# Perceiver block on one core: the cross-attention's scores as three products of split words, split by ScalarE and GpSimd

## The chip, the core and the metric

The kernel runs on one NeuronCore of a Trainium2 chip. A core has five engines with a queue each: TensorE (PE; its weight loads are listed as PEld), VectorE (DVE), ScalarE (ACT), GpSimd (POOL) and SyncE (SP), which here only issues DMAs. They meet through semaphores. All matmuls write to PSUM, eight banks of 128 partitions by 512 float32 words. The metric is the time of one launch in microseconds (us).

## The reference

Six residual steps run on latents `x` of 2 batches by 32 tokens by 512. The change touches one, the grouped-query cross-attention over 512 context rows per batch:

```python
B, Q, K, D = (1, 128, 6404, 512)      # sizes in force here: batch 2, Q 32, K 512, D 512
H, KVH, HD = (32, 8, 128)
q = (hidden_states @ Wq.T).reshape(bsz, q_len, H, HD).transpose(0, 2, 1, 3)
k = (cross_attention_states @ Wk.T).reshape(bsz, kv_len, KVH, HD).transpose(0, 2, 1, 3)
v = (cross_attention_states @ Wv.T).reshape(bsz, kv_len, KVH, HD).transpose(0, 2, 1, 3)
q = _rmsnorm(q, q_norm_w)
k = _rmsnorm(jnp.repeat(k, GROUPS, axis=1), k_norm_w)
scores = jnp.einsum('bhqd,bhkd->bhqk', q, k) * (1.0 / np.sqrt(HD)) + attention_mask
probs = jax.nn.softmax(scores, axis=-1)
out = jnp.einsum('bhqk,bhkd->bhqd', probs, v)
return out.transpose(0, 2, 1, 3).reshape(bsz, q_len, H * HD) @ Wo.T
```

Ahead of it stand a quantised cross-attention, a self-attention and a mixture-of-experts layer, behind it a thresholded self-attention and a gated linear layer; a layer norm goes before each.

## The kernel before

Every engine's program is written out by hand, in one straight order. Two things run interleaved on PE. The first is the main line of the six steps. The second is the key and value projection of the later cross-attention, which does not depend on the latents: 32 units of 12 matmuls (`fill`, L331), dealt out in pieces named in the list FILL. The piece "rest" ends with unit 30, the piece "last" is unit 31. These 12 matmuls are already of split words: a float32 word is written as an upper part, which ScalarE makes by copying to the type float32r, and a lower part, the difference, which VectorE makes (L703); upper by upper, upper by lower and lower by upper add up in PSUM. ScalarE copies each finished value unit from PSUM to V (L1041).

The cross-attention itself (L552 to L599 on PE) works in 16 units, one per key head and batch. Unit u has a 128 by 128 block of queries, 4 heads by 32 tokens (`qTx`), and a 128 by 512 block of keys (`kT`). For unit u these steps follow one another:

- PE, L575: the scores, one float32 matmul of 512 columns (the trace has two records for it). I call it S(u).
- DVE, L914: adds the mask and takes the row extreme ("pmax"), PSUM to SBUF.
- ACT, L1153: the exponential ("exp"), with its row sum.
- DVE, L921 and L922: reciprocal and scaling of the row ("pn").
- PE, L585: four transposes, T(u).
- ACT, L1162: copies them out of PSUM ("ptb").
- PE, L594: four products with V, PV(u). DVE copies the result out, L906.
- PE, L563: for each pair of units the output projection, 16 records, OH.

PE's order is S(k), T(k-2), PV(k-3), and OH behind PV in every even iteration from k = 6. So S(k) stands in front of everything else of its iteration. S(0) stands between the pieces "rest" and "last" of the projection. ScalarE's order is exp(u), ptb(u-2); VectorE's is pmax(u), reciprocal and pn(u-1), copy out of PV(u-4). The scores rotate over three PSUM banks, the other PSUM tiles over two. GpSimd has nothing to do in the 16 units; before them and behind them it makes the reciprocal roots of the norms.

Of the kernel before, what the change touches and what calls it, by code (L numbers as in the profile page):

```python
# [16 lines left out]
F32 = mybir.dt.float32  # L17
F32R = mybir.dt.float32r
BF16 = mybir.dt.bfloat16
ALU = mybir.AluOpType  # L20
ACT = mybir.ActivationFunctionType
AX_X = mybir.AxisListType.X

P = 128
B, S, D = 2, 32, 512
# [6 lines left out]
H, KVH, HD = 32, 8, 128  # L32
# [11 lines left out]
C_N = 450  # L44

FB_EB, FB_SB, FB_SB3, FB_N = 0, 2048, 2304, 2816
# [17 lines left out]
KUNITS = 16  # L64
# [19 lines left out]
silu_in silu_done h_ready hT_psum hT_ready  # L84
qsq_done qms_ready rq_ready qn_ready qnT_psum qTx_ready
kv_unit_done kraw_ready kms_ready kms_eps rk_ready kn_ready kT_psum kT_ready v_ready
sx_done pmax_ready pexp_done pn_ready ptx_psum ptx_ready ox_done otx_ready
lq_done lk_done lv_done lqk_sb vg_ready vg2_ready qd_psum kd_psum qd_ready kd_ready ls_done ls_shift le_done
at_ready lo_done lo_ready of_psum of_ready ly_done
xa_done ge_in ge_done xm_ready xmT_psum xmT_ready f_done fin_ready  # L90
# [3 lines left out]
def build(nc, x_d, cst_d, fb_d, rw_d, ctx_d, kv_d, items_d, mask_d, late_d, l1w_d, out_d):  # L94
    with ExitStack() as ctx:
        def sb(name, shape, dt=F32):
            return ctx.enter_context(nc.sbuf_tensor(name, shape, dt))

        s = {name: ctx.enter_context(nc.semaphore(name)) for name in SEMS}
# [7 lines left out]
        lastw = sb("lastw", [P, 8, SLOT])  # L107
        kT = sb("kT", [P, KVH, B, CTX])
        V = sb("V", [P, 2, TILES, 512])
        r1 = sb("r1", [P, FB_N])  # L110
        r2 = sb("r2", [P, 3072])
        x = sb("x", [T, D])
        xn = sb("xn", [T, D])
        xT = sb("xT", [P, KC, T])
        cst = sb("cst", [P, C_N])
        ksq = sb("ksq", [P, 512])
        kn = sb("kn", [P, 3, 512])
        nmask = kn[:, 2, :]
# [45 lines left out]
        qTx = r1[:, 0:2048].rearrange("p (g b n) -> p g b n", b=B, n=P)  # L164
# [11 lines left out]
        of = lastw[:, 5, 0:256].rearrange("p (i t) -> p i t", i=4)  # L176

        xm, xmT = lastw[0:T, 5, 256:320], lastw[0:T, 5, 320:384]

        SBANKS = (6, 0, 1)  # L180
        QBANKS, KBANKS = (3, 4, 5, 6), (7, 0, 1, 2)
# [23 lines left out]
        def bank(n):  # L205
            return ps[:, n, :]
# [100 lines left out]
        def _(pe):  # L307
# [69 lines left out]
            for kc in range(KC):  # L377
                mm = pe.transpose(xqTp[:, kc, :], xq[:, P * kc:P * kc + P], identb)
# [5 lines left out]
            for kc in range(KC):  # L384
                for b in range(B):
                    for n, row0, lhs in ((3, S * b, xqT[:, kc, S * b:S * b + S]), (4, T + S * b, onesb)):
                        mm = pe.matmul(ps[row0:row0 + S, n, :], lhs, q2[:, 4 * b + kc, :],
                                       start=(kc == 0), stop=(kc == KC - 1))
# [7 lines left out]
            for i, n in ((I_WK, 3), (I_WQ, 4)):  # L396
                item(i)
                w = slot(i).rearrange("p (k n) -> p k n", k=KC)
# [151 lines left out]


            NU = KVH * B  # L552
            pe.wait_ge(s["kT_ready"], KUNITS)
            pe.wait_ge(s["qTx_ready"], 8)

            def out_heads(g):
                i = I_XO + g
                item(i)
# [8 lines left out]

            for k in range(NU + 3):
                if k < NU:
                    g, b = k // B, k % B  # L570
                    if k >= 3:
                        pe.wait_ge(s["pmax_ready"], k - 2)
                    elif k:
                        pe.wait_ge(s["v_ready"], KUNITS - 2 + k)
                    pe.matmul(bank(SBANKS[k % 3]), qTx[:, g, b, :], kT[:, g, b, :],  # L575
                              start=True, stop=True).then_inc(s["sx_done"], 1)
                    if k == 0:
                        fill("last")
                u = k - 2
                if 0 <= u < NU:  # L580
                    pe.wait_ge(s["pn_ready"], u + 1)
                    if u >= 2:
                        pe.wait_ge(s["ptx_ready"], u - 1)
                    for j in range(4):
                        mm = pe.transpose(ps[:, (2, 5)[u % 2], P * j:P * j + P], pb[u % 3][:, P * j:P * j + P], ident)  # L585
                    mm.then_inc(s["ptx_psum"], 1)
                u = k - 3
                if 0 <= u < NU:
                    g, b = u // B, u % B
                    pe.wait_ge(s["ptx_ready"], u + 1)  # L590
                    if u >= 2:
                        pe.wait_ge(s["otx_ready"], u - 1)
                    for j in range(4):
                        mm = pe.matmul(ps[:, 3 + u % 2, 0:P], V[:, g // 4, 4 * b + j, HD * (g % 4):HD * (g % 4) + HD],  # L594
                                       ptb[u % 2][:, P * j:P * j + P], start=(j == 0), stop=(j == 3))
                    mm.then_inc(s["ox_done"], 1)
                if u >= 3 and u % 2 == 1:
                    out_heads(u // 2 - 1)
# [411 lines left out]
        def _(act):  # L1010
# [136 lines left out]
            evac("rest")  # L1147

            NU = KVH * B
            for u in range(NU + 2):  # L1150
                if u < NU:
                    act.wait_ge(s["pmax_ready"], u + 1)
                    act.activation(pb[u % 3], pb[u % 3], ACT.Exp, bias=pmx[:, u:u + 1], scale=-1.0,  # L1153
                                   accum_out=psm[:, u:u + 1]).then_inc(s["pexp_done"], 1)
                if u == 0:
                    evac("last")
                if u >= 2:
                    v = u - 2
                    act.wait_ge(s["ptx_psum"], v + 1)
                    if v >= 2:  # L1160
                        act.wait_ge(s["ox_done"], v - 1)
                    act.activation(ptb[v % 2], bank((2, 5)[v % 2]), ACT.Copy).then_inc(s["ptx_ready"], 1)  # L1162

            copy_xT(4)
            copy_qk(lambda out, src: act.activation(out, src, ACT.Copy), act, 0)
# [20 lines left out]
        @block.gpsimd  # L1186
        def _(pool):
            def evac(name):
                for u in ended(*FILL_TO[name]):
                    k = key_of(u)  # L1190
                    if k is not None:
                        pool.wait_ge(s["kms_ready"], k + 1)
                        pool.tensor_scalar(kms[k % 2], kms[k % 2], LN_EPS, None, ALU.add).then_inc(s["kms_eps"], 1)  # L1193
                        pool.wait_ge(s["kms_eps"], k + 1)
                        if k >= 2:
                            pool.wait_ge(s["kn_ready"], k - 1)
                        pool.tensor_tensor(rk[k % 2], kms[k % 2], nhalf, ALU.pow).then_inc(s["rk_ready"], 1)  # L1197

            def rsqrt_var(n):
                pool.wait_ge(s["var_ready"], n + 1)  # L1200
                pool.tensor_tensor(rstd, ve, nhalf[0:T, 0:1], ALU.pow).then_inc(s["rstd_ready"], 1)  # L1201

            pool.memset(vbd, 0.0).then_inc(s["vbd_zero"], 1)
            pool.wait_ge(s["const_ready"], 1)
            rsqrt_var(0)
            rsqrt_var(1)
            for name in ("mix", "ln1", "heads", "soft1", "pv1"):
                evac(name)
            rsqrt_var(2)
            for name in ("ln2", "route", "ffn1", "ffn2", "ffn3", "ffn4"):  # L1210
                evac(name)
            rsqrt_var(3)
            evac("ln3")
            for m in range(4):
                pool.wait_ge(s["qms_ready"], m + 1)
                pool.tensor_tensor(kms_q(m), kms_q(m), nhalf, ALU.pow).then_inc(s["rq_ready"], 1)
            evac("q0")
            evac("rest")
            evac("last")
            rsqrt_var(4)  # L1220
            rsqrt_var(5)

# [83 lines left out]
```

## Time and profile before

| | us |
|---|---|
| three runs | 264.18, 261.75, 264.03; median 264.03 |
| the profiled execution | 264.18 |
| span of its trace | 262.3 |
| PE busy | 246.6 (94%) |
| DVE busy | 113.5 (43%) |
| ACT busy | 108.7 (41%) |
| POOL busy | 29.5 (11%) |

The span is from the first to the last instruction in the trace; 1.9 us lie around it. Matmuls are pipelined and their ends are modelled, so start-to-start distances are the better measure for PE. The chain that ended last follows the last instruction back to what released it, step by step; in it the overlap of neighbours has been taken out. "Idle before" is what an engine waited ahead of a row, with the engine that ended the wait.

### The profile page before, as it was taken

The numbers are of one execution on the slowest core, as the hardware profiler recorded it, in microseconds if no ns is written. First come the engines' busy times: TensorE is split into PE (matmuls) and PEld (weight loads), VectorE is DVE, ScalarE is ACT, GpSimd is POOL, SyncE is SP. The second block draws the span as 40 slices with busy tenths as digits, with TensorE's granted clock in tenths as the row PEclk, the third lists the DMA queues.
The fourth block names the chain that finished last, engine by engine and source line by source line (L and its number), as shares of the span: only waits on it lengthen the run. The fifth ranks groups of instructions, "written<-read, shape, count | busy, mean of one in ns | idle before, by whom it ended". The sixth has DMA issues, their size and how long they took to land.

```text
span 262.3 us, 4537 instructions
## 1 busy us (share of the span) xinstructions
PE 246.6 (94%) x1802; PEld 165.7 (63%) x1806; DVE 113.5 (43%) x322; ACT 108.7 (41%) x292; POOL 29.5 (11%) x47
## 2 busy tenths in 40 slices
PE   7889999999998999599999999999999999999693
PEld 3667798877343657133788888757666667465551
DVE  2788843672842305323423210055444441356454
ACT  4688103846242136413597732255333340033000
POOL 1000000243010012113133310000000000100010
PEclk9999999999999999689999999999999999997798
DMA  6999939549689999089940001049974000000000
GB/s 177 348 410 422 413 97 356 240 148 395 186 355 431 422 417 407 25 297 364 422 201 2 0 1 40 2 162 422 432 296 160 31 2 0 2 1 2 5 0 20
DMA packets 9093, 53.25 MB, mean 203 GB/s; under 512 B 1200, under 2 KB 1456, under 8 KB 3184
## 3 DMA queue, kind: packets, MB, share of 16 engines
q1 hardware_dynamic: 9072, 52.97, 52.2%
q8 instruction: 14, 0.23, 0.4%
q14 instruction: 7, 0.06, 0.1%
HBM read 52.83 MB, written 0.13 MB: 202 GB/s over the span
## 4 chain that ended last, share of the span: by engine, by line
PE 80%; DMA 6%; DVE 5%; ACT 4%; issue 1%; SPq 1%; DVEq 0%; POOL 0%; ACTq 0%; POOLq 0%
PE ps L331 30%; PE ps L542 6%; PE ps L594 6%; PE ps L563 6%; PE ps L575 5%; PE ps L362 4%; PE ps L455 3%; DMA ring<-in_items 3%; PE ps L401 3%; PE ps L505 3%; PE ps L585 3%; DMA kT<-in_kv 3%; PE ps L340 2%; PE ps L346 1%; PE ps L615 1%
## 5 line engine op out<-in xcount | busy, mean ns | idle before, releaser
L331 PE MATMUL ps<-wsp,cts 128*128 128x512 f32 x384 | 95.4, 399 | 1.3 <-DVE wsp L703 1.3
L331 PEld LDWEIGHTS ps<-wsp,cts 128*128 128x128 f32 x384 | 70.0, 188 | 18.9 <-issue 2.5
L914 DVE CUSTOM_DVE_ANT_0 r<-ps,kn 128x512 f32<-128x512 f32 x16 | 11.1, 691 | 31.9 <-PE ps L575 31.9
L693 DVE TENSOR_SCALAR kn<-kn,sc 128x128 f32<-128x128 f32 x64 | 13.9, 280 | 22.2 <-POOL sc L1197 22.2
L1153 ACT ACTIVATE r<-r,sc 128x512 f32<-128x512 f32 x16 | 11.6, 723 | 24.3 <-DVE sc L914 24.3
L542 PE MATMUL ps<-ring,xT 128*64 128x512 f32 x64 | 17.2, 693 | 3.0 <-ACT xT L1057 3.0
L1036 ACT ACTIVATE ksq<-kn 128x128 f32<-128x128 f32 x64 | 19.0, 298 | 0.5
L1201 POOL TENSOR_TENSOR sc<-sc 64x1 f32<-64x1 f32 x6 | 3.6, 608 | 133.1 <-DVE sc L722 99.8
L1041 ACT ACTIVATE V<-ps 128x512 f32<-128x512 f32 x16 | 9.5, 596 | 19.8 <-PE ps L331 19.7
L594 PE MATMUL ps<-r,V 128*128 128x128 f32 x128 | 17.0, 277 | 0.1
L1197 POOL TENSOR_TENSOR sc<-sc 128x4 f32<-128x4 f32 x16 | 16.7, 1043 | 1.3
L575 PE MATMUL ps<-kT,r 128*128 128x512 f32 x32 | 16.8, 612 | 0.0
L594 PEld LDWEIGHTS ps<-r,V 128*128 128x128 f32 x128 | 15.5, 192 | 0.5 <-ACT r L1162 0.5
L455 PE MATMUL ps<-ring,xT 128*64 128x512 f32 x64 | 14.8, 598 | 0.7 <-DMA ring<-in_items 0.7
L563 PE MATMUL ps<-ring,lastw 128*64 128x256 f32 x128 | 15.4, 385 | 0.0
L1028 ACT ACTIVATE kn<-ps 128x512 f32<-128x512 f32 x16 | 9.5, 593 | 9.2 <-PE ps L331 9.1
L585 PEld LDWEIGHTS ps<-cst,r 128*128 128x128 f32 x64 | 7.8, 141 | 8.8 <-issue 5.3
L542 PEld LDWEIGHTS ps<-ring,xT 128*64 128x64 f32 x64 | 5.0, 158 | 13.1 <-issue 9.9
L1019 ACT ACTIVATE kT<-ps 128x512 f32<-128x512 f32 x16 | 9.5, 592 | 9.0 <-PE ps L340 9.0
L1193 POOL TENSOR_SCALAR sc<-sc 128x4 f32<-128x4 f32 x16 | 4.0, 248 | 71.5 <-ACT ksq L1036 70.6
L1036 ACT ACTIVATION_READ_ACCUMULATOR ksq<-kn 128x1 f32 x64 | 12.0, 187 | 0.0
L563 PEld LDWEIGHTS ps<-ring,lastw 128*64 128x64 f32 x128 | 8.6, 136 | 4.5
(197 smaller groups left out, 302.8 us busy)
## 6 DMA issues: line engine op xcount, KB each, us to landing
ring<-in_items SPq DMA_DIRECT2D x34, 1024.0 KB, 8.8
lastw<-in_l1w SPq DMA_DIRECT2D x5, 1024.0 KB, 9.1
kT<-in_kv SPq DMA_DIRECT2D x12, 256.0 KB, 6.1
V<-in_ctx SPq DMA_DIRECT2D x2, 1024.0 KB, 9.7
kT<-in_kv SPq DMA_DIRECT2D x2, 1024.0 KB, 10.1
lastw<-in_late SPq DMA_DIRECT2D x1, 1416.0 KB, 15.7
r<-in_fb SPq DMA_DIRECT2D x1, 1408.0 KB, 5.7
V<-in_kv SPq DMA_DIRECT2D x1, 1024.0 KB, 9.8
```

Of the source, the lines that this page charges most:

```text
L331: mm = pe.matmul(bank(u % 2), a, w, start=(kc == 0 and q == 0), stop=(kc == KC - 1 and q == 2))
L455: mm = pe.matmul(ps[T * h:T * h + T, n, :], xT[:, 2 * a + k, :], w[:, k, h, :], start=(a == 0 and k == 0), stop=(a == 1 and k == 1))
L542: mm = pe.matmul(ps[T * h:T * h + T, (3, 4, 6, 7)[m], :], xT[:, 2 * a + k, :], w[:, k, h, :], start=(a == 0 and k == 0), stop=(a == 1 and ...
L563: mm = pe.matmul(halves(7)[h], otx[:, GH * g + j, :], w[:, j, 256 * h:256 * h + 256], start=(g == 0 and j == 0), stop=(g == KVH - 1 and j ...
L575: pe.matmul(bank(SBANKS[k % 3]), qTx[:, g, b, :], kT[:, g, b, :], start=True, stop=True).then_inc(s["sx_done"], 1)
L585: mm = pe.transpose(ps[:, (2, 5)[u % 2], P * j:P * j + P], pb[u % 3][:, P * j:P * j + P], ident)
L594: mm = pe.matmul(ps[:, 3 + u % 2, 0:P], V[:, g // 4, 4 * b + j, HD * (g % 4):HD * (g % 4) + HD], ptb[u % 2][:, P * j:P * j + P], start=(j ...
L693: ins = dve.tensor_scalar(cols, cols, rk[v % 2][:, g:g + 1], None, ALU.mult)
L914: dve.tensor_tensor_reduce(pb[u % 3], bank(SBANKS[u % 3]), nmask, 1.0, 3.0e38, ALU.add, ALU.min, pmx[:, u:u + 1]).then_inc(s["pmax_ready"], 1)
L1036: ins = act.activation(ksq[:, head], kn[:, k % 3, head], ACT.Square, scale=float(HD ** -0.5), accum_out=kms[k % 2][:, g:g + 1])
L1153: act.activation(pb[u % 3], pb[u % 3], ACT.Exp, bias=pmx[:, u:u + 1], scale=-1.0, accum_out=psm[:, u:u + 1]).then_inc(s["pexp_done"], 1)
L1197: pool.tensor_tensor(rk[k % 2], kms[k % 2], nhalf, ALU.pow).then_inc(s["rk_ready"], 1)
```

## The change

The scores of a unit are now three products of split words in float32r, summed in the same PSUM bank: upper queries by upper keys, upper by lower, lower by upper. A new function `high(u)` on ScalarE copies the keys (128 by 512) and the queries (128 by 128) of unit u to the upper tiles; GpSimd subtracts these from the originals and writes the lower tiles, keys first. There are two sets of tiles, so unit u uses the set of unit u-2, and `high(u)` waits until S(u-2) is done. PE waits ahead of S(k) for both tiles of both kinds. The two waits that stood once ahead of the 16 units on PE (all keys, all queries) now stand once on ScalarE. `high(0)` and `high(1)` run on ScalarE ahead of its loop; `high(u+2)` stands at the end of iteration u, behind exp(u) and ptb(u-2), and in iteration 0 behind the copy of value unit 31. The new tiles lie over memory that is free by then (the projection's key tiles, squares, a part of the biases); `cst` moves to another address.

```diff
+        khi, klo = [spl[:, 7 + i, :] for i in range(2)], [spl[:, 4 + i, :] for i in range(2)]
+        qhi, qlo = [spl[:, 6, P * i:P * i + P] for i in range(2)], [spl[:, 6, P * i:P * i + P] for i in (2, 3)]
...
             NU = KVH * B
-            pe.wait_ge(s["kT_ready"], KUNITS)
-            pe.wait_ge(s["qTx_ready"], 8)
-
...
-                    g, b = k // B, k % B
...
-                    pe.matmul(bank(SBANKS[k % 3]), qTx[:, g, b, :], kT[:, g, b, :],
-                              start=True, stop=True).then_inc(s["sx_done"], 1)
+                    pe.wait_ge(s["sh_ready"], 2 * k + 2)
+                    pe.wait_ge(s["sl_ready"], 2 * k + 2)
+                    for q, (a, w) in enumerate(((qhi, khi), (qhi, klo), (qlo, khi))):
+                        mm = pe.matmul(bank(SBANKS[k % 3]), a[k % 2], w[k % 2], start=(q == 0), stop=(q == 2))
+                    mm.then_inc(s["sx_done"], 1)
...
+            def high(u):
+
+                if u >= 2:
+                    act.wait_ge(s["sx_done"], u - 1)
+                act.activation(khi[u % 2], kT[:, u // B, u % B, :], ACT.Copy).then_inc(s["sh_ready"], 1)
+                act.activation(qhi[u % 2], qTx[:, u // B, u % B, :], ACT.Copy).then_inc(s["sh_ready"], 1)
+
+            act.wait_ge(s["kT_ready"], KUNITS)
+            act.wait_ge(s["qTx_ready"], 8)
+            for u in range(2):
+                high(u)
             for u in range(NU + 2):
...
+                if u + 2 < NU:
+                    high(u + 2)
...
+            for u in range(KVH * B):
+                pool.wait_ge(s["sh_ready"], 2 * u + 2)
+                pool.tensor_tensor(klo[u % 2], kT[:, u // B, u % B, :], khi[u % 2].bitcast(F32), ALU.subtract)\
+                    .then_inc(s["sl_ready"], 1)
+                pool.tensor_tensor(qlo[u % 2], qTx[:, u // B, u % B, :], qhi[u % 2].bitcast(F32), ALU.subtract)\
+                    .then_inc(s["sl_ready"], 1)
```

PE's program around S(0), where the projection's last two pieces meet the first scores; L331 is a projection matmul, L575 the scores. Before:

```order
L331 MATMUL ps<-wsp,cts 128x512 x11
L575 MATMUL ps<-kT,r 128x512 [waits qTx_ready,kT_ready]
L331 MATMUL ps<-wsp,cts 128x512 [waits v_ready]
L331 MATMUL ps<-wsp,cts 128x512 x11
L575 MATMUL ps<-kT,r 128x512 [waits v_ready] x2
L585 MATMUL ps<-cst,r 128x128 [waits pn_ready]
L585 MATMUL ps<-cst,r 128x128 x3
L575 MATMUL ps<-kT,r 128x512 [waits pmax_ready]
```

The same place in the changed kernel, where every line number is a few higher (L338 is the projection, L581 the scores, L591 the transposes):

```order
L338 MATMUL ps<-wsp,cts 128x512 x11
L581 MATMUL ps<-spl 128x512 [waits sl_ready,sh_ready]
L581 MATMUL ps<-spl 128x512 x2
L338 MATMUL ps<-wsp,cts 128x512 [waits v_ready]
L338 MATMUL ps<-wsp,cts 128x512 x11
L581 MATMUL ps<-spl 128x512 [waits sl_ready,sh_ready,v_ready]
L581 MATMUL ps<-spl 128x512 x2
L581 MATMUL ps<-spl 128x512 [waits sl_ready,sh_ready,v_ready]
L581 MATMUL ps<-spl 128x512 x2
L591 MATMUL ps<-cst,r 128x128 [waits pn_ready]
L591 MATMUL ps<-cst,r 128x128 x3
L581 MATMUL ps<-spl 128x512 [waits sl_ready,sh_ready,pmax_ready]
```

PE's order has not moved; each scores matmul has become three, and each first one waits for the split tiles.

ScalarE's program at the same place, from the copies of value units 26 to 30 on; L1041 is such a copy, L1153 exp, L1162 ptb. Before:

```order
L1041 ACTIVATE V<-ps 128x512 [waits kv_unit_done] x5
L1153 ACTIVATE r,sc<-r,sc 128x512 [waits pmax_ready]
L1041 ACTIVATE V<-ps 128x512 [waits kv_unit_done]
L1153 ACTIVATE r,sc<-r,sc 128x512 [waits pmax_ready] x2
L1162 ACTIVATE r<-ps 128x512 [waits ptx_psum]
L1153 ACTIVATE r,sc<-r,sc 128x512 [waits pmax_ready]
```

In the changed kernel (L1047 is the value copy, L1161 and L1162 are the upper keys and queries, L1171 exp, L1180 ptb):

```order
L1047 ACTIVATE V<-ps 128x512 [waits kv_unit_done] x5
L1161 ACTIVATE spl<-kT 128x512 [waits qTx_ready,kT_ready]
L1162 ACTIVATE spl<-r 128x128
L1161 ACTIVATE spl<-kT 128x512
L1162 ACTIVATE spl<-r 128x128
L1171 ACTIVATE r,sc<-r,sc 128x512 [waits pmax_ready]
L1047 ACTIVATE V<-ps 128x512 [waits kv_unit_done]
L1161 ACTIVATE spl<-kT 128x512 [waits sx_done]
L1162 ACTIVATE spl<-r 128x128
L1171 ACTIVATE r,sc<-r,sc 128x512 [waits pmax_ready]
L1161 ACTIVATE spl<-kT 128x512 [waits sx_done]
L1162 ACTIVATE spl<-r 128x128
```

The first upper tiles stand behind the copy of value unit 30, those of unit 2 behind the copy of value unit 31, and from then on each pair stands behind an exponential. GpSimd gets 32 subtractions (L1242 keys, L1244 queries) behind its last norm of the keys; of each pair the first waits for both upper tiles:

```order
L1217 TENSOR_TENSOR sc<-sc 128x4 [waits kn_ready,kms_eps]
L1242 TENSOR_TENSOR spl<-kT,spl 128x512 [waits sh_ready]
L1244 TENSOR_TENSOR spl<-r,spl 128x128
L1242 TENSOR_TENSOR spl<-kT,spl 128x512 [waits sh_ready]
L1244 TENSOR_TENSOR spl<-r,spl 128x128
```

VectorE's and SyncE's programs are the same as before.

## Rows read from the trace of the kernel before

**Rows 1.** Busy time by stage: window, its length, busy us (instructions), clock, DMA

```profile
core 0: us, PE busy (x) PEld busy (x) DVE busy (x) ACT busy (x) POOL busy (x), PEclk, DMA share, GB/s
...
169.50:182.50 13.00, 12.56 (x65) 8.45 (x64) 6.96 (x23) 6.96 (x16) 0.00 (x0) 1.00 0.66 258
182.50:215.00 32.50, 32.44 (x223) 22.29 (x221) 14.83 (x52) 13.21 (x32) 0.00 (x0) 1.00 0.51 201
```

**Rows 2.** Chain that ended last, in order of time: start us, us, what

```profile
164.99 4.31 PE ps L331 x19
169.29 0.86 PE ps L575 x2
170.15 2.77 PE ps L331 x12
172.92 0.87 PE ps L575 x2
...
180.46 0.86 PE ps L575 x2
...
182.65 0.86 PE ps L575 x2
...
186.72 1.06 PE ps L575 x2
...
191.29 1.88 PE ps L563 x16
193.17 1.06 PE ps L575 x2
```

**Rows 3.** Timeline from S(0) to S(1): start us, us, instructions [idle before]

```profile
169.33 0.60 ACT L1041 ACTIVATE V<-ps 128x512 f32<-128x512 f32 x1 [2.12 <-PE ps L331]
...
172.54 0.41 PEld L575 LDWEIGHTS ps<-kT,r 128*128 128x128 f32 x2
172.76 0.59 PE L575 MATMUL ps<-kT,r 128*128 128x512 f32 x1
...
172.96 0.60 ACT L1041 ACTIVATE V<-ps 128x512 f32<-128x512 f32 x1 [1.07 <-PE ps L331]
```

**Rows 4.** Timeline of one unit in the even stage

```profile
188.94 1.02 PE L575 MATMUL ps<-kT,r 128*128 128x512 f32 x2
...
190.00 0.69 DVE L914 CUSTOM_DVE_ANT_0 r<-ps,kn 128x512 f32<-128x512 f32 x1 [0.69 <-PE ps L575]
...
190.74 0.72 ACT L1153 ACTIVATE r<-r,sc 128x512 f32<-128x512 f32 x1 [0.89 <-DVE sc L914]
190.81 0.48 DVE L922 TENSOR_SCALAR r<-r,sc 128x512 f32<-128x512 f32 x1
...
191.46 0.58 ACT L1162 ACTIVATE r<-ps 128x512 f32<-128x512 f32 x1
```

**Rows 5.** ACT's groups by shape: xcount | busy us, mean ns of one | idle before

```profile
L1036 ACT ACTIVATE ksq<-kn 128x128 f32<-128x128 f32 x64 | 19.0, 298 | 0.5
...
L1052 ACT ACTIVATE wsp<-kT 128x512 fp32r<-128x512 f32 x4 | 2.5, 631 | 1.4 <-DMA kT<-in_kv 1.4
```

**Rows 6.** DVE's groups by shape

```profile
L703 DVE TENSOR_TENSOR wsp<-kT,wsp 128x512 fp32r<-128x512 f32 x4 | 2.7, 692 | 1.3 <-ACT wsp L1052 1.3
...
L871 DVE TENSOR_TENSOR r<-r 128x128 f32<-128x128 f32 x1 | 0.3, 292 | 0.2 <-ACT r L1114 0.2
```

**Rows 7.** POOL's groups by shape

```profile
L1203 POOL MEMSET r<- 128x1024 f32 x1 | 1.0, 952 | 0.3 <-POOLq L1295 0.3
```

**Rows 8.** Windows of one us around a pause of PE

```profile
106.00:107.00 1.00, 0.00 (x0) 0.00 (x0) 0.00 (x0) 1.00 (x1) 0.92 (x2) 0.85 0.08 33
107.00:108.00 1.00, 0.14 (x2) 0.14 (x4) 0.42 (x1) 0.81 (x2) 0.18 (x1) 0.50 0.00 0
...
113.00:114.00 1.00, 1.00 (x6) 0.38 (x4) 0.00 (x0) 0.00 (x0) 0.00 (x0) 0.74 0.60 213
```

**Rows 9.** Timeline of PE behind that pause

```profile
107.86 9.88 PE L542 MATMUL ps<-ring,xT 128*64 128x512 f32 x32 [2.99 <-ACT xT L1057]
...
118.33 3.65 PE L542 MATMUL ps<-ring,xT 128*64 128x512 f32 x16
```

More of the change, by code:

```diff
@@ L86 @@
 kv_unit_done kraw_ready kms_ready kms_eps rk_ready kn_ready kT_psum kT_ready v_ready
-sx_done pmax_ready pexp_done pn_ready ptx_psum ptx_ready ox_done otx_ready
+sh_ready sl_ready sx_done pmax_ready pexp_done pn_ready ptx_psum ptx_ready ox_done otx_ready
 lq_done lk_done lv_done lqk_sb vg_ready vg2_ready qd_psum kd_psum qd_ready kd_ready ls_done ls_shift le_done
@@ L109, in build @@
         V = sb("V", [P, 2, TILES, 512])
-        r1 = sb("r1", [P, FB_N])
         r2 = sb("r2", [P, 3072])
@@ L113, in build @@
         xn = sb("xn", [T, D])
+        cst = sb("cst", [P, C_N])
+        with nc.sbuf_tensor("spl", [P, 9, 512], F32R) as spl:
+            pass
+        r1 = sb("r1", [P, FB_N])
         xT = sb("xT", [P, KC, T])
-        cst = sb("cst", [P, C_N])
         ksq = sb("ksq", [P, 512])
```

## The prediction

> **What bounds the kernel now.** I read the page first: PE is busy 94% of the span. Then the windows by stage: in the 32.5 us of the even stretch of the cross-attention PE is busy 32.44 us, while ACT is busy 13.21, DVE 14.83 and POOL not at all [rows 1]. The chain in order of time says the same: from unit 30 of the projection to the last unit it is PE's matmuls nearly end to end. S(0) starts at 169.29 right behind "rest", "last" follows and ends at 172.92. A unit without an output projection takes 182.65 - 180.46 = 2.19 us; a pair with one takes 193.17 - 186.72 = 6.45 us [rows 2]. So PE's own work sets the pace, and fewer cycles on PE are worth their full length, so long as nobody else has to be waited for. The timelines show who else there is: where each value copy ends, and when pmax, exp and ptb of a unit run [rows 3, 4].
>
> **What PE saves.** A scores matmul costs 0.86 us on the chain, 1.06 behind an output projection [rows 2]. Three float32r products of the same 512 columns cost what L331's cost: 4.31 / 19 = 0.227 each and 2.77 / 12 = 0.231 [rows 2], so 0.68. The saving is 0.18 us a unit, 2.9 for 16, if the 0.2 extra behind OH stays (I keep it: it is a switch of weights that three products need too). A pair would fall from 6.45 to 6.09, a unit without OH from 2.19 to 2.01.
>
> **What the split costs.** The upper keys are like L1052's copy to float32r of the same shape, 0.63; the upper queries like a 128 by 128 activation, 0.30 [rows 5]. Back to back I count 0.9 for the pair. Between "rest" and "last" it stands on the path; in the units ACT has the room (13.21 busy of 32.5 [rows 1], and 10 pairs more are 9).
> The subtraction on POOL isn't in this trace. The cheapest neighbour is the same subtraction on DVE, 0.69 and 0.29, together 0.98 [rows 6]. The other bound comes from POOL's memset: 1024 words in 0.95 us, 0.93 ns a word written [rows 7]; with two operands read and one written, three such streams one behind the other would be 1.43 and 0.36, and with some 0.25 us to start each, 2.3 for the pair. I take two streams: 0.95 + 0.24, plus 0.25 each, rounded down to 1.65 for the pair. It lies in the middle, since a two-operand loop on a slower engine is nearer to POOL's own row than to DVE's.
> The Trainium skill (GPSIMD Engine Reference, section "Elementwise — side-by-side cycle accounting") gives a float32 add of 2048 words on GpSimd as 4497 ns, nearly twice VectorE's. By it the pair would be an estimated 1.4 us and a start-up, the sum below some 0.5 us less. No row here shows it.
>
> **Term 1, the start.** S(0) used to follow "rest" at once. Now PE stops, with "last" queued behind S(0). ACT's copy of unit 30 runs from 169.33 to 169.93 [rows 3]; high(0) lasts until 170.8; POOL until 172.5; from weight load to matmul PE needs 0.22 (172.54 to 172.76 [rows 3]), so S(0) starts at 172.7, and PE has stood 3.4 us. Less the 0.18 saved, "last" ends 3.2 us later, at 176.1. **+3.2.**
>
> **Term 2, the first units.** Count from the end of "last", X. ACT copies unit 31 (X + 0.64), then makes high(2) (1.54), POOL subtracts (3.2), S(2) starts at X + 3.4. The old one stood right behind S(1), at X + 0.87. From here one unit hangs on the one two before it, because high(u+2) is queued behind exp(u) and ptb(u-2). The loop from S(u) to S(u+2), by [rows 4]: S start to pmax 1.06 less 0.18 = 0.88; to exp 0.74; to ptb 0.72; ptb 0.57; high 0.9; POOL 1.65; hand-offs and weight load 0.25. Together 5.7 us for two units. Before S(6) no output projection stands in PE's program, so PE alone would need 2 x 2.01 = 4.0. S(4) is at X + 9.1 and S(6) at X + 14.8; before, S(6) was at 182.65 - 172.92 = X + 9.73 [rows 2]. **+5.1.**
>
> **Term 3, the even stage.** With OH in each pair PE needs 6.09, more than 5.7: the split hides and PE saves its 0.18 in each of the ten units from S(6) on. **-1.8.**
>
> **Term 4, the clock.** The trace has a pause like that of term 1: PE stood 2.99 us and the granted clock fell within it from full to half, 2.4 to 1.2 GHz (0.85 in the window 106 to 107, 0.50 after), and came back between 113 and 114 [rows 8]. The 32 matmuls behind it took 9.88 us where 16 of the same later took 3.65 [rows 9]: about 2.9 us lost. Our pause is longer. Behind it stand 0.68 + 2.77 = 3.45 us of full-rate work, so half clock costs up to about that; behind X the loop of term 2 covers much of it. The fall may come late or the return early: between 0 and 2.9 I take **+2.4.**
>
> **The rest.** DVE's and SP's programs are unchanged, and a later start leaves the DMAs of OH's weights more time. ACT needs no other table: Copy and Exp alternated in this loop already. Moved addresses cost nothing that a row shows. The stages behind the cross-attention are not touched.
>
> The sum: 3.2 + 5.1 - 1.8 + 2.4 = +8.9 on the profiled 264.18, which is 273.1; the median stands 0.15 lower. **273 us.**
>
> **Rivals.**
> - *No fall of the clock* (terms 1 to 3 alone, +6.5): 270.7. For it: only one such pause is at hand. Against: ours is longer, and there the fall came about 1.8 us into it (the pause began at 107.86 - 2.99 = 104.87, and 0.85 of the window from 106 to 107 means 106.7 [rows 8, 9]). 0.18.
> - *POOL is dear*, 2.3 for the pair, the upper bound. The price enters once in term 1, once before S(2) and twice in the loop: 4 x 0.65 = 2.6. The loop becomes 6.35, over PE's 6.09, in 4.5 pairs: 1.2. With the clock 276.9. For it: three streams are what the subtraction does. 0.14.
> - *VectorE and GpSimd hold each other up.* pn(u) runs 0.49 right behind pmax(u+1), about when POOL starts on unit u+2. If one waits for the other, the loop is 5.7 + 0.5 = 6.2: +1.0 before S(6), +0.5 behind it: 274.6. The row that speaks for a special path: pn does 512 words in 0.48, pmax and the subtraction in 0.69 [rows 4, 6]. 0.08. The Trainium skill (SBUF — State Buffer, "Who interferes with whom") says that a VectorE instruction in a two-port mode and a GpSimd instruction exclude each other for the whole instruction; this is how the half microsecond would come about.
> - *The clock falls again* in the second wait of PE, from S(1)'s end at X + 0.7 to X + 3.4, and the four units up to S(6) run at half rate: PE then needs 4 x 2 x 2.0 = 16 us for them where the loop takes 11.4, so 273.1 + 4.6 = 277.7. 0.05.
> - *Not slower*: POOL is so cheap that the hand-offs nearly vanish. Each 0.1 off the pair is 0.4 off the sum. At 0.98, DVE's price, terms 1 to 3 still give +3.8 (268.0, without the clock). Only below 0.6 for both subtractions would it be within 1% (+2.3, 266.5), the pause then being 2.4 us and the clock likelier to hold. Below about 0.03 it would break even, so faster has next to nothing for it. 0.05.
>
> My forecast itself has 0.50.
>
> **The numbers.** The forecast's own spread is 270.5 to 275, from the clock's 0 to 2.9 and POOL's 1.4 to 1.9. To hold 8 in 10 the range takes in the first four rivals, at the lower end with a POOL between 0.98 and 1.65 and no fall of the clock, at the upper the dear POOL and the second fall: 267.5 to 278. A measurement of this kernel can tell about 1%, 2.6 us. Slower by over 1% (over 266.7): all cases but the last, 0.93. Within 1%: 0.05. Faster: 0.02, for a term that I don't see.
>
> **What would show it.** Term 1: PE idle some 3.4 us ahead of S(0), its releaser POOL's subtraction, which ACT's upper tiles precede. Term 2: S(2) starts 3.4 us behind the end of "last", and starts two units apart lie 5.7 us apart up to S(6). Term 3: pairs of about 6.1 us, PE's idle small; a pair above 6.4 says that the loop has become the bound. Term 4: a granted clock of 0.5 around S(0). The product: 0.23 us each; if float32r between float32 matmuls cost more, term 3 is wrong. The prediction fails as a whole if S(0) does not wait, or if the units behind S(6) gain or lose more than 0.4 us a pair.

## The result and the profile after

The changed kernel takes 272.28 us (median of 12 runs), the kernel before, timed beside it, 264.23. The ratio is 1.028, with a 95% interval of 1.023 to 1.034: about 7.5 to 8 us slower. Medians are over all executions; the ratios leave out those more than 1.5% above the kernel's fastest, and the profiled one, at 273.58, is just among these. Its span is 271.7. Its page, part 1, in busy us, share of the span and count:

```profile
PE 248.0 (91%) x1818; PEld 172.2 (63%) x1822; DVE 120.8 (44%) x322; ACT 120.2 (44%) x324; POOL 57.8 (21%) x79
```

PE is busy for 248.0 us against 246.6, but in a longer span. The times are best compared over one stretch, which I call the stage: from the end of "rest" to the end of the last output projection, by the chain of work in order of time. Before it ran from 169.29 [rows 2] to 224.78, 55.5 us; its last row there is

```profile
221.18 3.60 PE ps L563 x32
```

In the changed kernel it runs from 168.41 to 234.47, 66.1 us:

```profile
159.78 8.63 PE ps L338 x38
...
230.87 3.60 PE ps L567 x32
```

That is 10.6 us more. This execution came to the stage 0.9 us sooner, and the tail behind it is 0.3 us shorter, which leaves the 9.4 us between the two spans.

The timeline of the start, which answers to [rows 3] (start us, us, instruction, what ended the idle time):

```profile
168.43 0.60 ACT L1047 ACTIVATE V<-ps 128x512 f32<-128x512 f32 x1 [2.12 <-PE ps L338]
168.93 0.62 ACT L1161 ACTIVATE spl<-kT 128x512 fp32r<-128x512 f32 x1
169.45 0.30 ACT L1162 ACTIVATE spl<-r 128x128 fp32r<-128x128 f32 x1
...
169.82 1.26 POOL L1242 TENSOR_TENSOR spl<-kT,spl 128x512 fp32r<-128x512 f32 x1 [18.49 <-ACT spl L1162]
...
171.05 0.46 POOL L1244 TENSOR_TENSOR spl<-r,spl 128x128 fp32r<-128x128 f32 x1
...
171.65 1.62 PE L581 MATMUL ps<-spl 128*128 128x512 f32 x3 [3.25 <-POOL spl L1244]
...
173.06 4.92 PE L338 MATMUL ps<-wsp,cts 128*128 128x512 f32 x12
```

One engine after the other: value copy, upper keys, upper queries, lower keys, lower queries, and then PE after 3.25 us of idleness. But S(0) now takes 1.62 us for three products, and "last" 4.92 for its twelve, where the chain before had 2.77 [rows 2]. Windows of one us, whose columns are those of [rows 1], say why; the third number from the right is the granted clock:

```profile
169.00:170.00 1.00, 0.00 (x0) 0.00 (x0) 0.00 (x0) 1.00 (x4) 0.18 (x1) 1.00 0.00 0
170.00:171.00 1.00, 0.00 (x0) 0.00 (x0) 0.00 (x0) 0.46 (x2) 1.00 (x1) 0.77 0.00 0
171.00:172.00 1.00, 0.35 (x1) 0.38 (x2) 0.00 (x0) 0.00 (x0) 1.00 (x3) 0.50 0.00 0
...
177.00:178.00 1.00, 1.00 (x5) 0.81 (x4) 0.00 (x0) 0.00 (x0) 0.00 (x0) 0.82 0.00 0
...
180.00:181.00 1.00, 0.00 (x0) 0.00 (x0) 0.96 (x1) 0.99 (x4) 1.00 (x2) 0.89 0.98 410
181.00:182.00 1.00, 0.58 (x2) 0.51 (x3) 0.00 (x0) 0.00 (x0) 1.00 (x2) 0.50 1.00 418
...
187.00:188.00 1.00, 0.80 (x5) 0.54 (x4) 0.46 (x1) 0.96 (x3) 0.78 (x2) 0.70 0.97 393
```

The clock fell to half in the pause ahead of S(0), came back at the end of "last", 6.8 us later, and fell a second time in the pause ahead of S(2), from 178.7 to 181.4, for another 6.8 us. The chain of work in order of time gives the first units and the even stage, as [rows 2] did:

```profile
181.42 1.63 PE ps L581 x3
...
187.93 0.94 PE ps L581 x3
...
193.74 0.93 PE ps L581 x3
...
197.88 0.89 PE ps L581 x3
...
204.00 0.90 PE ps L581 x3
```

S(2), S(4), S(6) start at 181.42, 187.93 and 193.74: 6.5 and 5.8 us apart, where two such units took 4.4. From S(7) on a pair takes 204.00 - 197.88 = 6.12 us, where it took 6.45. From S(6) to the end of the stage it is 40.7 us against 42.1 before.

GpSimd's and VectorE's groups by shape:

```profile
L1242 POOL TENSOR_TENSOR spl<-kT,spl 128x512 fp32r<-128x512 f32 x16 | 20.4, 1276 | 42.3 <-ACT spl L1162 42.0
...
L1244 POOL TENSOR_TENSOR spl<-r,spl 128x128 fp32r<-128x128 f32 x16 | 8.6, 540 | 0.0
```

```profile
L928 DVE TENSOR_SCALAR r<-r,sc 128x512 f32<-128x512 f32 x16 | 15.0, 937 | 0.6
```

The second is pn: it took 487 ns before and takes 937 on average now, though its line is the same. The timeline shows two kinds:

```profile
179.41 1.27 POOL L1242 TENSOR_TENSOR spl<-kT,spl 128x512 fp32r<-128x512 f32 x1 [6.25 <-ACT spl L1162]
...
179.53 1.43 DVE L928 TENSOR_SCALAR r<-r,sc 128x512 f32<-128x512 f32 x1
...
180.64 0.64 POOL L1244 TENSOR_TENSOR spl<-r,spl 128x128 fp32r<-128x128 f32 x1
...
189.72 0.49 DVE L928 TENSOR_SCALAR r<-r,sc 128x512 f32<-128x512 f32 x1
```

Beside a subtraction of keys on GpSimd pn takes 1.43 us and ends 0.28 behind it; with GpSimd free it takes 0.49, as in all 16 units of the kernel before. The subtraction of queries behind it takes 0.64 in place of 0.46.

### The profile page after: what moved, and what is told of

Its sections match the earlier page's. It is cut to its first block, busy times and chain, and to the rows that moved or that the text cites. A ratio compares the mean times of both kernels' runs of the same rounds, so it can differ in the third digit from the quotient of the medians.

```text
span 271.7 us, 4649 instructions
## 1 busy us (share of the span) xinstructions
PE 248.0 (91%) x1818; PEld 172.2 (63%) x1822; DVE 120.8 (44%) x322; ACT 120.2 (44%) x324; POOL 57.8 (21%) x79
## 4 chain that ended last, share of the span: by engine, by line
PE 77%; ACT 6%; DMA 6%; DVE 5%; POOL 2%; issue 2%; SPq 1%; DVEq 0%; ACTq 0%; POOLq 0%
PE ps L338 30%; PE ps L549 6%; PE ps L567 5%; PE ps L600 5%; PE ps L581 5%; PE ps L369 4%; PE ps L462 3%; DMA ring<-in_items 3%; DMA kT<-in_kv 3%; PE ps L408 3%; PE ps L512 3%; PE ps L347 2%; PE ps L591 2%; PE ps L353 1%; POOL spl L1242 1%
## 5 line engine op out<-in xcount | busy, mean ns | idle before, releaser
L338 PE MATMUL ps<-wsp,cts 128*128 128x512 f32 x384 | 97.2, 404 | 1.1 <-DVE wsp L709 1.1
L338 PEld LDWEIGHTS ps<-wsp,cts 128*128 128x128 f32 x384 | 71.6, 192 | 18.9 <-issue 2.3
L1242 POOL TENSOR_TENSOR spl<-kT,spl 128x512 fp32r<-128x512 f32 x16 | 20.4, 1276 | 42.3 <-ACT spl L1162 42.0
L581 PE MATMUL ps<-spl 128*128 128x512 f32 x48 | 17.1, 470 | 7.7 <-POOL spl L1244 6.2
L1171 ACT ACTIVATE r<-r,sc 128x512 f32<-128x512 f32 x16 | 11.6, 723 | 21.4 <-DVE sc L920 21.1
L1047 ACT ACTIVATE V<-ps 128x512 f32<-128x512 f32 x16 | 9.5, 596 | 21.8 <-PE ps L338 21.6
L549 PE MATMUL ps<-ring,xT 128*64 128x512 f32 x64 | 16.1, 655 | 3.0 <-ACT xT L1063 3.0
L600 PE MATMUL ps<-r,V 128*128 128x128 f32 x128 | 17.8, 285 | 0.1
L600 PEld LDWEIGHTS ps<-r,V 128*128 128x128 f32 x128 | 16.4, 200 | 0.3 <-ACT r L1180 0.3
L581 PEld LDWEIGHTS ps<-spl 128*128 128x128 f32 x48 | 9.0, 214 | 11.8 <-issue 10.9
L928 DVE TENSOR_SCALAR r<-r,sc 128x512 f32<-128x512 f32 x16 | 15.0, 937 | 0.6
L462 PE MATMUL ps<-ring,xT 128*64 128x512 f32 x64 | 14.8, 598 | 0.3 <-DMA ring<-in_items 0.3
## 6 DMA issues: line engine op xcount, KB each, us to landing
V<-in_ctx SPq DMA_DIRECT2D x2, 1024.0 KB, 10.5
kT<-in_kv SPq DMA_DIRECT2D x2, 1024.0 KB, 10.5
```

The lines of the kernel that those rows point to most:

```text
L338: mm = pe.matmul(bank(u % 2), a, w, start=(kc == 0 and q == 0), stop=(kc == KC - 1 and q == 2))
L462: mm = pe.matmul(ps[T * h:T * h + T, n, :], xT[:, 2 * a + k, :], w[:, k, h, :], start=(a == 0 and k == 0), stop=(a == 1 and k == 1))
L549: mm = pe.matmul(ps[T * h:T * h + T, (3, 4, 6, 7)[m], :], xT[:, 2 * a + k, :], w[:, k, h, :], start=(a == 0 and k == 0), stop=(a == 1 and ...
L581: mm = pe.matmul(bank(SBANKS[k % 3]), a[k % 2], w[k % 2], start=(q == 0), stop=(q == 2))
L928: dve.tensor_scalar(pb[v % 3], pb[v % 3], prc[:, v:v + 1], None, ALU.mult).then_inc(s["pn_ready"], 1)
L1242: pool.tensor_tensor(klo[u % 2], kT[:, u // B, u % B, :], khi[u % 2].bitcast(F32), ALU.subtract)\
```

## The experiments

My theory was that of the prediction: PE gains 0.18 us a unit, and loses more in a start that nobody covers, in a falling clock, and in a hand-off loop ahead of S(6). Against it stood A, that three products cost what one float32 product costs; B, that GpSimd and VectorE hold each other up throughout; and C, that the low clock is hidden behind the hand-offs. "Stage" below is the stretch defined above, in the profiled execution of each kernel: one execution each, so it also holds what the clock did in that one. Ratios are to the kernel before, timed beside, with their 95% intervals.

**The upper tiles of units 0 and 1 made early.** `high(0)` and `high(1)` moved into the piece "rest":

```diff
                     for i in ACT_SPLIT_AFTER.get(u, ()):
                         split(i)
+                    if u == 26:
+                        act.wait_ge(s["kT_ready"], KUNITS)
+                        act.wait_ge(s["qTx_ready"], 8)
+                        for early in range(2):
+                            high(early)
...
-            for u in range(2):
-                high(u)
```

> The changed kernel with ScalarE's upper tiles of units 0 and 1 made earlier: behind the copy of value unit 26, inside the piece rest, and not behind that of unit 30. Everything else as changed; the upper tiles of unit 2 still stand behind the copy of value unit 31. Theory (the loss is the pause ahead of S(0) with its fall of the clock, and then the wait ahead of S(2)): S(0) follows rest at once, last runs at full clock, the 3.2 and some 2.4 us of these two terms go, so about 266.5 us, with 2.6 us of PE still idle ahead of S(2). Rival A (the three products themselves cost as much as the float32 one, and the loss is spread over the units): only the pause of 3.2 us goes, and less than 1 us of anything else, 269. Rival B (GpSimd and VectorE hold each other up in every unit): 268 or more, with pairs above 6.45 us behind S(6).

Measured: 266.95 us, ratio 1.015 (1.009 to 1.020); stage 59.0. The chain:

```profile
173.76 0.69 PE ps L581 x3
174.45 2.75 PE ps L338 x12
...
180.63 0.94 PE ps L581 x3
...
186.26 0.93 PE ps L581 x3
...
192.07 0.93 PE ps L581 x3
...
229.19 3.60 PE ps L567 x32
```

S(0) follows "rest" at once and "last" runs at full clock. Of the stage's 10.6 us, 7.0 are gone: 3.2 of the pause, 2.9 of slow work behind it, and 0.9 because no clock fell in the pause ahead of S(2) either, which the edit doesn't explain. The wait ahead of S(2) is there as before, 3.4 us from the end of "last" (177.20 to 180.63). With the clock at full up to S(6), the loop shows its bare length, 5.63 and 5.81 us, and S(6) comes 14.9 us behind the end of "last". This execution as a whole took 271.73 us, more than the median, because its clock was at half from 35.8 to 49.8 us, long before the stage.

By the ratios the edit is worth less than in the two traces: 1.4% or 3.6 us, where 5.6 were expected. The changed kernel doesn't lose as much to the clock in each execution as in the profiled one. Rival A is out as the main cause by the length of S(0), 0.69 us at full clock against 0.86 before [rows 2].

**Four sets of tiles.** Units 0 to 3 are split in "rest", and iteration u makes the upper tiles of unit u+4.

```diff
+        khi += [wsp[:, 0, 0, 512 * i:512 * i + 512] for i in range(2)]
+        klo += [wsp[:, 0, 0, 512 * i:512 * i + 512] for i in (2, 3)]
...
-                if u + 2 < NU:
-                    high(u + 2)
+                if u + 4 < NU:
+                    high(u + 4)
...
-            for i in range(5):
+            for i in range(4):
                 sp.dma_start(lastw[:, i, :], l1w_d[i]).then_inc(s[f"l1w_in{i}"], 16)
...
+            sp.wait_ge(s["sx_done"], KVH * B)
+            sp.dma_start(lastw[:, 4, :], l1w_d[4]).then_inc(s["l1w_in4"], 16)
```

> Four sets of split tiles in place of two: units 0 to 3 are split inside the piece rest, and at the end of iteration u ScalarE makes the upper tiles of unit u+4. The two further sets of keys lie in the memory of the last linear layer's weights, whose DMA is issued only behind S(15). Theory: S(u+4) hangs on S(u), not S(u+2) on S(u), so a loop of 5.8 us stands against four units of 2.0 to 3.1 us each, nothing on PE waits, and PE's saving of 0.18 us in each of 16 units is all that is left: 261.3 us, 2.9 less than before the change. Rival A (products cost the same): 264.2. Rival B (GpSimd and VectorE hold each other up): the subtraction is then the bound in the units ahead of S(6), which stay above 2.2 us, and the time is 264 or more. Against all three: the late DMA shows at the end if it isn't hidden.

Measured: 263.97 us, ratio 0.998 (0.993 to 1.003); stage 56.7. The loss is gone, but PE's saving too, so the forecast of 261.3 missed; rival B had named 264 or more. The chain ahead of T(0), where L929 is pmax, L937 pn and L600 the transposes:

```profile
178.62 0.69 DVE r L929
...
179.43 1.45 DVE r L937
...
181.59 1.14 DVE r L937
...
182.78 1.08 PE ps L600 x4
...
189.51 1.58 DVE r L937
...
227.53 3.60 PE ps L576 x32
```

With nothing else in the way, the slow pn is on the path: T(0) waits for pn(0) of 1.45 us, pn(1) is slow too, and T(0) itself takes 1.08 for four transposes because the clock had fallen to half in that wait. Behind S(5) a pn of 1.58 us holds PE up once more. Rival B's place was not quite right: it is VectorE's pn, and not the subtraction, that PE waits for.

**The product alone.** Units 0 and 1 are split early, as in the first run, and all later units multiply these same tiles: the splits of units 2 to 15 are left out, so this kernel's attention is not the right one. It shows what PE's part alone is worth.

```diff
-                    pe.wait_ge(s["sh_ready"], 2 * k + 2)
-                    pe.wait_ge(s["sl_ready"], 2 * k + 2)
+                    pe.wait_ge(s["sh_ready"], 2 * min(k, 1) + 2)
+                    pe.wait_ge(s["sl_ready"], 2 * min(k, 1) + 2)
...
-            for u in range(KVH * B):
+            for u in range(2):
                 pool.wait_ge(s["sh_ready"], 2 * u + 2)
```

> The product form alone. Only units 0 and 1 are split, inside the piece rest, and all later units multiply these two sets again: the splits of units 2 to 15 are left out, on ScalarE and on GpSimd. PE's matmuls are those of the changed kernel. Theory: 2.9 us below the kernel before, 261.3. Rival A (three weight loads and three products cost as much as one float32 product): 264.2 or more.

Measured: 259.53 us, ratio 0.989 (0.983 to 0.994); stage 53.2. The product form is worth 2.3 us of the stage, about 3 of the whole. The stage's two ends:

```profile
168.56 0.69 PE ps L581 x3
...
218.12 3.60 PE ps L567 x32
```

**Matmuls in the two pauses.** Nothing waits less, but PE isn't idle:

```diff
+                    if k in (0, 2):
+                        warm_pause = cst[:, 0:256].bitcast(BF16)
+                        for _ in range((14, 0, 11)[k]):
+                            pe.matmul(bank(7), warm_pause[:, 0:P], warm_pause, start=True, stop=True)
                     pe.wait_ge(s["sh_ready"], 2 * k + 2)
```

> The changed kernel with matmuls that nobody reads in PE's two waits: 14 bf16 matmuls of 512 columns ahead of S(0), about 3.0 us, and 11 ahead of S(2), about 2.3 us. No wait is shorter. Theory (two falls of the clock are part of the loss): granted clock 1.00 from S(0) on, last ends 3.45 us behind the start of S(0) where it took 6.4, S(2) to S(4) 5.8 us where it took 6.5, in all 268 to 269 us. Rival C (the low clock is hidden behind the hand-offs and costs nothing): 272 as changed.

Measured: 269.85 us, ratio 1.021 (1.014 to 1.028); stage 62.5, 3.5 less than the changed kernel's. The granted clock is 1.00 in the whole stage. The chain:

```profile
172.67 0.94 PE ps L585 x3
173.60 2.78 PE ps L338 x12
...
179.80 0.94 PE ps L585 x3
...
185.44 0.93 PE ps L585 x3
```

S(0) and "last" take 3.7 us where they took 6.35; S(2) to S(4) takes 5.6 where it took 6.5. S(2) starts 3.4 us behind the end of "last" as before, so no wait is shorter; the low clock did cost time in the changed kernel's trace, and rival C is out for it. In the ratios the difference is 0.8%, 2.0 us, and their intervals overlap (1.014 to 1.028 and 1.023 to 1.034): the traces show that the useless work shortens the stage, the times alone do not. Not each execution of the changed kernel loses as much to the clock as the profiled one: its mean granted clock was 0.958 there, and 0.947 to 0.984 over the twelve.

**The hand-off alone.** Everything split and waited for, then one float32 product:

```diff
-                    for q, (a, w) in enumerate(((qhi, khi), (qhi, klo), (qlo, khi))):
-                        mm = pe.matmul(bank(SBANKS[k % 3]), a[k % 2], w[k % 2], start=(q == 0), stop=(q == 2))
+                    mm = pe.matmul(bank(SBANKS[k % 3]), qTx[:, k // B, k % B, :], kT[:, k // B, k % B, :],
+                                   start=True, stop=True)
```

> The hand-off alone: all of the change but the product. ScalarE and GpSimd split every unit and PE waits for it, but then multiplies the unsplit float32 words in one matmul as before the change. Theory (product form gains 0.18 us a unit, hand-offs cost the rest): slower than the changed kernel, pairs behind S(6) 6.45 us and not 6.13, together some 2.3 us more: 274 to 275. Rival A (the three products cost as much): 272, pairs of the same length.

Measured: 274.63 us, ratio 1.042 (1.036 to 1.048); pairs behind S(6) 202.10 - 195.65 = 6.45 us, as before the change. The changed kernel has 1.028, so the product form is worth 1.4%, 3.6 us, by this side, and 3.0 by the run of the product alone. The stage is 66.2 us, no longer than the changed kernel's, because in this execution the clock was at half for 3.4 us in it and not for 13.6; behind S(6), where both clocks were full, it takes 42.4 us against 40.7.

**pn in another form.** One argument more:

```diff
-                    dve.tensor_scalar(pb[v % 3], pb[v % 3], prc[:, v:v + 1], None, ALU.mult).then_inc(s["pn_ready"], 1)
+                    dve.tensor_scalar(pb[v % 3], pb[v % 3], prc[:, v:v + 1], None, ALU.mult, ALU.add,
+                                      accum_out=sc[:, 258:259]).then_inc(s["pn_ready"], 1)
```

> The changed kernel with VectorE's scaling of the row (pn) in the form that also writes a row sum, into a column that nobody reads. In the changed kernel pn took 0.49 us alone and 1.43 to 1.55 us where GpSimd was subtracting. If that is a wait for what GpSimd holds, and the new form doesn't need it, pn takes one length everywhere, about 0.7 us. Theory: pn becomes even, GpSimd's subtraction of the queries is 0.46 us everywhere (now up to 0.64), the loop ahead of S(6) shortens by 0.2 us a turn and the whole by under 1 us: 271 to 272. Rival B (this mutual hold is a main part of the loss): 269 or less.

Measured: 273.81 us, ratio 1.041 (1.034 to 1.048); stage 65.5, 0.6 less than the changed kernel's. All executions of pn by its source line, min/median/max in ns:

```profile
L928 DVE TENSOR_SCALAR_CACHE_REDUCE r<-r,sc x16: 745/746/747, 178.6 to 223.7; 128x512 f32<-128x512 f32 x16
```

The form does what was thought: 745 to 747 ns always, beside GpSimd or not, and the subtraction of queries is back at 0.46. In the stage it gains the 0.2 us a turn that were expected: S(2) comes 3.2 us behind "last" and not 3.4, and the two turns take 6.3 and 5.6 us and not 6.5 and 5.8. With two sets the mutual hold costs 0.6 us, and is no main part of the loss.

The kernel's time missed the expectation of 271 to 272, and its ratio is above the changed kernel's. The cause is open. The profiled execution isn't slower than the changed kernel's (272.31 against 273.58). The mean granted clock was 0.942 to 0.960 in all four executions, so they lost more to the clock than most of the changed kernel's; why is not shown.

**A slower GpSimd.** One more subtraction of queries per unit:

```diff
+                pool.tensor_tensor(sc_free[:, P * (u % 4):P * (u % 4) + P], qTx[:, u // B, u % B, :], qhi[u % 2].bitcast(F32), ALU.subtract)
                 pool.tensor_tensor(qlo[u % 2], qTx[:, u // B, u % B, :], qhi[u % 2].bitcast(F32), ALU.subtract)\
```

> The changed kernel with one more subtraction of the queries on GpSimd in each unit, into memory that nobody reads: some 0.46 us more for each unit. Theory (GpSimd stands on the path once ahead of S(0), once ahead of S(2) and in two turns up to S(6), and behind S(6) a loop of 5.8 us has 0.3 us of room in a pair of 6.13): 4 x 0.46 = 1.8 us more up to S(6), and 0.2 us in each of 4.5 pairs behind it, 275 in all. Rival (GpSimd is hidden but for the start): 0.5 us more.

Measured: 276.13 us, ratio 1.038 (1.031 to 1.045), 1% above the changed kernel's, with intervals that just overlap; stage 68.1, 2.0 more than the changed kernel's, and both clock falls as long as there. PE waits 0.4 us more ahead of S(0) and of S(2); S(2), S(4), S(6) are 6.9 and 6.2 us apart, 0.4 more each; and behind S(6) the pair is longer as well:

```profile
203.32 0.90 PE ps L581 x3
...
209.52 0.93 PE ps L581 x3
...
215.76 0.94 PE ps L581 x3
```

The first pair takes 6.20 us and the next 6.24, where it was 6.12. GpSimd stands on the path in the start and in the loop, as thought. Behind S(6) the addition costs 0.1 us a pair and not the 0.2 that I had allowed: on the chain it is 0.42 us, so the loop becomes 5.81 + 0.42 = 6.23, which is what the pairs now take. Both S(9) at 209.52 and S(11) at 215.76 start 0.15 us behind the end of their lower queries, so the loop has become the bound there.

**Four sets and the other form of pn**, the two edits together.

> The four sets of split tiles together with pn in the form that also writes a row sum. With four sets alone PE's saving was nearly all lost: T(0) waited for pn(0), which took 1.45 us beside GpSimd's subtraction, pn(1) and pn(2) alike. Theory (that wait is for what GpSimd holds): pn takes about 0.7 us everywhere, T(0) starts 0.7 us sooner, no fall of the clock in the first units, and the stage is 2 to 3 us shorter than with four sets alone: 261.5, 1% below the kernel before the change. Rival (pn is slow for another reason, or the remaining loss is in PE's work): as with four sets alone, 263.5.

Measured: 260.60 us, ratio 0.991 (0.987 to 0.994); stage 53.4, within 0.3 us of the product alone. This version is 0.9% faster than the kernel before. No clock fell in the stage. In its chain pn and the accumulator's read take 0.75 together, and S(4), S(5), S(6) are 2.0 us apart:

```profile
166.60 0.69 PE ps L590 x3
...
171.56 0.75 DVE r L937 x2
...
175.47 0.70 PE ps L590 x3
...
177.50 0.69 PE ps L590 x3
...
179.53 0.69 PE ps L590 x3
...
216.42 3.60 PE ps L576 x32
```

Against the four sets alone the stage is 3.3 us shorter: T(0) comes 1.1 us sooner, the work from T(0) to S(5) takes 1.5 less at full clock, and 0.7 are the second slow pn. By the ratios it is 0.7%, 1.8 us, and the two intervals just overlap.

**The control**: the kernel before with the other form of pn and nothing else.

> The kernel before, with nothing changed but pn in the form that also writes a row sum: the control for the four sets with that form. GpSimd does nothing in these units, so there is nothing to be held up by. Theory (the form only helps where GpSimd subtracts): pn takes 0.75 us in place of 0.49, 0.3 us later to T(0) at most, else hidden behind PE: between 0 and 0.5 us more than before. Rival (the form itself is what made the four sets fast): 1 us or more below the kernel before.

Measured: 262.99 us beside 262.86, ratio 1.002 (0.999 to 1.004); stage 55.8 against 55.5. The form alone gains nothing; of these kernels it pays only where GpSimd subtracts.

## Why the prediction was right, and where its steps missed

The forecast was 273 us and slower; 272.28 and 1.028 were measured. The mechanism is the one forecast: an uncovered start, a loop that is longer than PE's work up to S(6) and hidden behind it, and a clock that falls. That the number came within 1 us is in part luck, as the sum at the end of this section shows. Step by step, by the profiled execution:

- *PE's saving* of 0.18 us a unit: the products are 0.23 us each at full clock and a pair fell to 6.12 (forecast 6.09). The extra 0.2 behind OH stayed (0.89 on the chain against 0.70). The product alone gave 2.3 us of the stage, where I had counted 2.9 for 16 units: the scores of units 0 to 3 stand ahead of waits for VectorE and ScalarE, so they gain 0.4 us together (from S(0) to S(4) 8.6 us against 9.0) and not 0.7.
- *The price of GpSimd*, for which only bounds existed: 1.28 for the keys and 0.46 for the queries alone, 1.7 for the pair, and 1.9 where VectorE interfered; I had taken 1.65. The slope is (1276 - 460) / 384 = 2.1 ns a word, by the 0.46 us that the queries' subtraction takes where VectorE doesn't interfere. The Trainium skill (GPSIMD Engine Reference, section "Elementwise — side-by-side cycle accounting") gives 4497 ns for a float32 add of 2048 words, by which a word would cost an estimated 2.2 ns. The trace agrees.
- *Term 1*: PE stood 3.2 us, forecast 3.4, with the engines in the forecast order. The run with early tiles removed the pause.
- *Term 4*: the clock fell in that pause, and S(0) with "last" took 6.35 us for 3.45 us of work: 2.9, the top of my 0 to 2.9, where I had put 2.4. My reading of the pause in the kernel before was off: 32 matmuls in 9.88 us, where 16 took 3.65, had lost 9.88 - 7.30 = 2.6 us, not 2.9 [rows 9]. The fall is not equal in each execution. In the profiles of the four kernels that have this pause, the clock was at half for 6.8, 3.4, 6.8 and 6.8 us (changed kernel, hand-off alone, other form of pn, slower GpSimd).
- *Term 2*: S(2) started 3.4 us behind "last", as forecast. The bare loop is 5.6 to 5.8 us (run with early tiles), forecast 5.7; there, with no fall of the clock, S(6) came 14.9 us behind "last", forecast 14.8, so the term itself is right at 5.1. In the changed kernel's profile S(6) came at 15.7, because the clock fell a second time. This was my fourth rival, at 0.05, and it happened; its price I put at 4.6 us, as if PE were then the bound for all four units. It was 0.9, since the loop hid most of the slow work and the clock was back at 187.6, ahead of S(4). The rival's chance was too low and its price too high: of five profiles with this pause empty, 2.5 to 3.1 us long, the clock fell in three (changed kernel, other form of pn, slower GpSimd) and held in two (early tiles, hand-off alone). Nothing in my working of term 2 asked what a pause of 2.7 us does to the clock, though term 4 had just priced one of 3.
- *Term 3*: -1.8 forecast, -1.4 measured; the loop did stay below the pair.
- *Rival three*, the mutual hold, is real as a mechanism and was mis-placed as a price. pn waits for GpSimd (1.43 against 0.49 us), and the queries' subtraction loses 0.18. With two sets PE comes to T(u) only behind S(u+2), which is later still, and making pn even gave 0.6 us of the stage, three times the 0.18; I had priced 1.5. With four sets pn itself is on the path: the stage is 56.7 with the plain form and 53.4 with the other. The Trainium skill (SBUF — State Buffer, "Who interferes with whom") says that VectorE's scalar form can use the ports it shares with GpSimd, that whoever comes second waits for the whole instruction, and that the form that writes its accumulator does not use them. The traces agree: pn ended only behind GpSimd's instruction, GpSimd's next one was longer by 0.18, and the other form took 0.746 us everywhere. One thing fits less well: pn ended 0.28 us behind GpSimd's instruction, less than its own 0.49, so not the whole of its length came after the wait.

Summed in the forecast's order the stage lost 3.2 - 0.2 + 2.9 + 6.0 - 1.4 = 10.5 us, 10.6 before rounding. The forecast had 8.9. Without the clock it would be 3.2 - 0.2 + 5.1 - 1.4 = 6.7, an estimate from the same rows and the run with early tiles, where the forecast had 6.5. The medians differ by 8.0, between the two, since the clock does not fall equally in each execution. One price of 2.4 us for the clock stood for one fall that cost 2.9 and a second that was left out and cost 0.9, when they came; that this meets the median is luck.

## What to carry to other kernels

When work moves from the bound engine to idle ones, price the hand-off as a loop: from the buffer's release, through each engine's queue in order, to its next use. It is hidden only where the bound engine has that much work between two uses of one buffer, and that has to be checked in the thinnest stretch (here the units without an output projection) and not in the average. The first use has no cover at all unless its preparation is placed ahead of the work before it. A pause of about 3 us on TensorE should be priced with the clock, as a range: here the half-rate work behind one such pause cost up to 2.9 us where PE was the bound and 0.9 us where a hand-off loop covered it, and in two of five profiles the clock did not fall in that second pause.

## What was not expected

- What the clock cost in the two pauses could be bought back with matmuls that nobody reads: in the profiled executions the stage went from 66.1 to 62.5 us.
- With GpSimd subtracting, VectorE's scaling of a row is cheaper in the form that is slower by itself: 0.75 us always, against 0.49 alone and up to 1.58 beside a subtraction. Together with four sets of tiles, of which units 0 to 3 are filled early, this turned a kernel 2.8% slower into one 0.9% faster.
- Behind S(6) the loop had only 0.3 us of room. One more subtraction of queries on GpSimd, 0.42 us on the chain, was enough to make the loop the bound, at 6.24 us a pair.
